# Moving work between steps of the time-mixing stage: which channel blocks use the GpSimd path, and where the next batch's statistics stand

**Profile.** How to read it: one execution, slowest core, us unless ns; L and a number is a source line. 1 busy time by engine, 2 the same in 40 slices (tenths; PEclk the granted TensorE clock), 3 DMA queues, 4 the chain that set the end, 5 groups by cost and what they waited for, 6 DMA issues and landing times.

```text
span 1163.7 us, 18834 instructions
## 1 busy us (share of the span) xinstructions
PE 1100.5 (95%) x5557; PEld 588.0 (51%) x5557; DVE 875.7 (75%) x1168; ACT 621.8 (53%) x958; POOL 468.2 (40%) x467
## 2 busy tenths in 40 slices
PE   3899898888899999999999999989999999999998
PEld 1677676677554444444444444434444444444443
DVE  6788998888887666465555555799887878878883
ACT  5699999997785333333333333355435454354430
POOL 2898889988012323232324244412111321113211
PEclk9999999999999999999999999999999999999999
DMA  7334555431199999989897979986767767677653
GB/s 289 146 148 158 201 216 209 156 140 73 76 223 260 299 315 301 288 252 298 240 295 221 302 222 292 262 310 237 260 246 274 286 236 260 244 277 281 241 190 108
DMA packets 196388, 271.55 MB, mean 233 GB/s; under 512 B 83024, under 2 KB 148608, under 8 KB 194560
## 3 DMA queue, kind: packets, MB, share of 16 engines
q1 hardware_dynamic: 196352, 271.12, 70.6%
HBM read 151.54 MB, written 100.66 MB: 217 GB/s over the span
## 4 chain that ended last, share of the span: by engine, by line
PE 70%; DVE 9%; issue 8%; ACT 5%; POOL 4%; DMA 2%; SPq 1%; ACTq 0%; DVEq 0%; POOLq 0%
PE psum L1782 28%; PE psum L1813 26%; PE psum L1726 4%; PE psum L1826 4%; DVE arena L1097 4%; PE psum L1630 2%; PE psum L1657 1%; PE psum L1634 1%; ACT arena L818 1%; DMA arena<-arena 1%; PE psum L1661 1%; DVE bns L1150 1%; POOL arena L636 1%; DVE mx L1186 1%; DMA arena<-h_spill 1%
## 5 line engine op out<-in xcount | busy, mean ns | idle before, releaser
L1782 PE MATMUL psum<-arena 128*128 128x512 bf16 x1776 | 383.6, 379 | 0.0
L1813 PE MATMUL psum<-arena 128*128 128x512 f16 x1520 | 331.2, 379 | 2.0 <-ACT arena L1062 1.2
L1782 PEld LDWEIGHTS psum<-arena 128*128 128x128 bf16 x1776 | 173.8, 98 | 209.3
L1024 ACT ACTIVATE arena<-psum,cols,sc 128x1024 f32<-128x1024 f32 x111 | 133.7, 1205 | 253.4 <-PE psum L1782 248.6
L1813 PEld LDWEIGHTS psum<-arena 128*128 128x128 f16 x1520 | 148.5, 98 | 182.1 <-ACT arena L1062 2.2
L1392 DVE TENSOR_REDUCE hmax<-arena 128x1024 f32 (+1 forms) x111 | 134.4, 1218 | 132.5 <-ACT arena L1024 132.1
L761 POOL TENSOR_TENSOR arena<-arena 128x1024 f32<-128x1024 f32 x32 | 86.0, 2698 | 285.6 <-DMA arena<-x_spill 279.5
L1045 ACT ACTIVATE arena<-arena,one 128x1024 f32<-128x1024 f32 x125 | 152.5, 1237 | 81.1 <-DMA arena<-h_spill 78.5
L1097 DVE TENSOR_TENSOR_SCAN arena<-dec,psum 128x511 f32<-128x511 f32 x126 | 145.8, 1200 | 0.0
L1474 DVE TENSOR_SCALAR arena<-arena 128x1024 f16<-128x1024 f32 x128 | 111.3, 873 | 39.7 <-ACT arena L1045 39.6
L592 POOL TENSOR_SCALAR arena<-arena,iw 128x1024 f32<-128x1024 f32 x32 | 35.8, 1119 | 172.9 <-DVE sc L1323 172.8
(11 more groups left out here) (172 smaller groups left out, 1318.2 us busy)
## 6 DMA issues: line engine op xcount, KB each, us to landing
arena<-h_spill SPq DMA_DIRECT2D x128, 512.0 KB, 4.5
h_spill<-arena SPq DMA_DIRECT2D x112, 512.0 KB, 4.3
arena<-in_L_ffn_w_dram SPq DMA_DIRECT2D x36, 512.0 KB, 4.8
arena<-in_ctx_dram SPq DMA_DIRECT2D x16, 1024.0 KB, 11.8
x_spill<-arena SPq DMA_DIRECT2D x8, 2048.0 KB, 6.6
arena<-x_spill SPq DMA_DIRECT2D x32, 512.0 KB, 5.3
out_dram<-arena SPq DMA_DIRECT2D x30, 512.0 KB, 2.7
arena<-in_x_dram SPq DMA_DIRECT2D x7, 2048.0 KB, 7.9
```

Of the source, the lines that this page charges most:

```text
L1024: nc.scalar.activation(HST[slot].rearrange("p (a s) -> p a s", a=2), psum[:, 2 * (slot % 2):2 * (slot % 2) + 2, :], ACT.Gelu, scale=sc1[:, ...
L1782: last = nc.tensor.matmul(bank(2 * (slot % 2) + h), W1S[jj][:, c, :], xqT(2 * tg_ + h)[:, c, :], start=(c == 0), stop=(c == NC - 1))
L1813: last = nc.tensor.matmul(bank(k), lhs[:, i, :], rhs[:, i, :], start=(i == 0 and not onto), stop=(i == KH - 1), skip_group_check=onto)
```

**Starting point.**

- median of 3 runs: 1165.59 us (1165.47 to 1166.45)
- profiled execution: 1165.47 us, span 1163.7 us
- busy, whole span: PE 95%, DVE 75%, ACT 53%, POOL 40%
- chain of waits, whole span: PE 70%, DVE 9%, issue 8%, ACT 5%, POOL 4%, DMA 2%
- costliest groups of the first stage: scans (L1097) 145.8 us, GpSimd's division (L652) 80.1, exp(k)·v (L636) 75.2
- period of a middle batch: about 33.4 us

**Task.**

```python
# x, ctx: (8, 512, 1024) f32;  C = 1024 channels, T = 512 steps
k = layernorm(x);  v = ctx
def step(carry, kv_t):            # per channel, over T
    aa, bb, pp = carry
    kt, vt = kv_t
    ww = u + kt
    q = max(pp, ww);  e1 = exp(pp - q);  e2 = exp(ww - q)
    y_t = (e1 * aa + e2 * vt) / (e1 * bb + e2)
    ww2 = pp + w                  # w = -exp(time_decay), u = time_first
    q2 = max(ww2, kt);  e1b = exp(ww2 - q2);  e2b = exp(kt - q2)
    return (e1b * aa + e2b * vt, e1b * bb + e2b, q2), y_t
x = x + tanh(g_xattn[0]) * scan(step)
x = x + tanh(g_ffn[0]) * quantised_ffn(layernorm(x), w1, b1, w2, b2)
```

**Change tried.** The steps on the GpSimd path become 0, 2, 5 and 7 in place of 2, 4, 6 and 7. The maximum over the squares of one tile of the batch before moves from VectorE's step 5 to step 4. VectorE's statistics of the next batch, one tile each in steps 0, 1 and 2, become one tile in step 0 and two in step 1. On ScalarE the sums of the next batch move from inside step 1 to the end of step 0, the squares from step 2 to step 1, the inverse root from step 3 to step 2. GpSimd forms the second pair of exp(k)·v of the next batch after the diagonal of step 6, where it had done so ahead of it.

```diff
-        BY_POOL = (2, 4, 6, 7)
+        BY_POOL = (0, 2, 5, 7)
...
         X2_SQUARE = {3: (0,), 4: (1,), 6: (2, 3)}
-        X2_MAX = {5: (0,), 6: (1,), 7: (2, 3)}
+        X2_MAX = {4: (0,), 6: (1,), 7: (2, 3)}
...
                 def batch(b, gen, gen_next, par, first, last):      # GpSimd
                     for s in range(NC):
-                        if s == 6 and not last:
-                            ekv(b + 1, gen_next, 1 - par, 0, (2, 3))
                         if not (last and s >= NC - 2):
                             diag(NC * b + s + 1, (s + 1) % NC)
                         if by_pool(s, last):
...
-                        if s == 5 and not last:
-                            ekv(b + 1, gen_next, 1 - par, 0, (0, 1))
+                        if s in (5, 6) and not last:
+                            ekv(b + 1, gen_next, 1 - par, 0, (2 * s - 10, 2 * s - 9))
...
-                def within(b, gen_next, par, s, first, last):      # ScalarE
+                def within(b, par, s, first, last):
                     def other():
                         if s == 0:
                             exp_k(b, par, 1, (2,))
                         elif s == 1 and not last:
-                            x_sums(b + 1, gen_next, 1 - par, ACT_TILES)
+                            x_squares(b + 1, 1 - par, ACT_TILES)
                         elif s == 2 and not last:
-                            x_squares(b + 1, 1 - par, ACT_TILES)
-                        elif s == 3:
-                            if not first:
-                                x2_mean(b - 1)
-                            if not last:
-                                x_rsqrt(b + 1, 1 - par)
+                            x_rsqrt(b + 1, 1 - par)
+                        elif s == 3 and not first:
+                            x2_mean(b - 1)
...
                         if s == 0:
                             exp_k(b, par, 1, (3,))
+                        if s == 0 and not last:
+                            x_sums(b + 1, gen_next, 1 - par, ACT_TILES)
...
-                        if s in DVE_TILES and not last:             # VectorE
-                            last_bn = x_bn(b + 1, gen_next, 1 - par, s)
-                            if s == DVE_TILES[-1]:
+                        if s < 2 and not last:
+                            for t in DVE_TILES[s:s + 1 + s]:
+                                last_bn = x_bn(b + 1, gen_next, 1 - par, t)
+                            if s:
                                 x_moments(last_bn, 1 - par, DVE_TILES)
```

More of the change, by code:

```diff
@@ L901, in batch @@
                         else:
-                            reciprocal(NC * b + s, s, within(b, gen_next, par, s, first, last))
+                            reciprocal(NC * b + s, s, within(b, par, s, first, last))
                         if s == 0:
                             exp_k(b, par, 1, (3,))
+                        if s == 0 and not last:
+                            x_sums(b + 1, gen_next, 1 - par, ACT_TILES)
                         if s in (4, 5) and not last:
```

**Forecast.** No engine alone was the bound; ScalarE's busy 31.05 us of a 33.40 us period set the ceiling. Gaining 0.9 us in each of 6 middle periods gives 5.4: 1165.6 - 5.4 = 1160.2 us, range 1152.5 to 1167.

**Outcome.** Run time went up by 0.98%.

| | before | after |
|---|---|---|
| median | 1165.53 us | 1176.29 us (1175.0 to 1177.2) |
| profiled execution | 1165.47 us, span 1163.7 us | 1176.73 us, span 1174.9 us |
| start of the first long run of feed-forward products (chain) | 371.60 us | 382.69 us |
| start of VectorE's statistics of the last middle batch | 223.91 us | 233.62 us |

The ratio is 1.0098 (95% interval 1.0084 to 1.0113): slower by 1%, 11 us. All of it is there when the long run of feed-forward products begins (382.69 - 371.60 = 11.1), and 9.7 of it by the last middle batch.

The account below looks back on a forecast made before the run.

Parts of the forecast that it names:

- balance as a ceiling: Recurrence stage: ScalarE's busy 31.05 us of a 33.40 us period taken as the limit, so at most 2.35 us a period to gain.
- hand-over loss: Recurrence stage: period time beyond ScalarE's 31.05 us, lost as ScalarE and VectorE starve in turn; 0.9 us a period counted on.
- the two tiles: VectorE's step 1: two tiles of statistics there, named as counting against the change, with no size given.
- the first batch: Start of the recurrence stage: the first batch, together with the last, was expected to come out about even.
- where the scaling goes: ScalarE: one scaling was said to move from the crowded end of the batch to step 0; no separate size.
- The wait of 1.95 us in step 6: VectorE waiting for ScalarE's scale_num; said to lose its cause there, as step 6 leaves the GpSimd path.
- GpSimd's wait for the inverse root: GpSimd waiting for ScalarE's root, 8.7 us in six periods; should end with the earlier root, mostly off the path.
- The rival that was named: Batch turn: scaling ahead of ScalarE's last reciprocal waits for transposes, exp(k)·v behind the diagonal; 0.9 us a period, 1171; slower 0.19.

**Why the prediction was wrong.**

The forecast was 1160.2 us, 5.4 faster; the time was 1176.29, 10.8 slower than the 1165.53 before.

**The main cause.** Two pieces of work were put in front of something that TensorE waits for. The first is the layer norm statistics of the next batch on VectorE: two tiles and the aggregates now stand between the scans of channel block 1 and those of block 2, where one tile stood. The second is on GpSimd: the addition of a numerator term (1.28 us) and the next diagonal (0.38 us) now stand ahead of the exp(k)·v products that the next batch's first transposes need. With the statistics back in their old steps and exp(k)·v ahead of both in the changed kernel, it took 1167.8 us, 0.19% over the kernel before in place of 0.98%. One alone gave less: with the statistics back 1172.1, with exp(k)·v ahead 1174.1. So some 9 of the 11 us go with the two together. TensorE's clock, which fell behind some of the longer waits, is part of that cost.

**The step that failed: balance as a ceiling.** The prediction took ScalarE's busy time, 31.05 us of a period of 33.40, as the bound, called the rest hand-over loss, and counted on 0.9 us of it, as the loads of the engines were close. The load of each engine hardly changed, and the period went to 34.7 us where the clock held. What set the period was the chain of waits through the engines, and it passed through VectorE's statistics. Moving the second tile and the aggregates onto it alone, in the kernel before, gave a period of 35.19 us where the clock held: 1.79 more, against 1.20 + 0.35 + 0.16 = 1.71 from the durations. The prediction named the two tiles, but gave them no price. It also put the first batch at nothing: VectorE's first statistics tile in the second batch began at 58.8 us in place of 56.4.

**A step that was misread: where the scaling goes.** The prediction said that one scaling leaves ScalarE's crowded end of the batch for step 0. In the program, ScalarE scales for a block one step ahead, so the scaling for block 0 is done in step 7 of the batch before. The old set has scalings in steps 5 and 6, the new one in 6 and 7: the end of the batch is as full as before. There GpSimd waited for the last reciprocal in the middle batches of the changed kernel, 1.6 us where the clock held and 2.2 to 3.2 where it fell; in the kernel before it did not wait there.

**Right in mechanism, no gain from it.** The wait of 1.95 us in step 6 has no cause left, but VectorE's waits for ScalarE's scaling added up to 22.2 us in six periods after, 19.5 before: steps 0, 5 and 7 took it over. GpSimd's wait for the inverse root went as said. That it mostly lay off the path fits a run too: with ScalarE's sums and squares alone moved, that wait grew from 8.7 to 11.4 us, and the time did not change (ratio 1.0006, interval 0.9993 to 1.0019).

**The rival that was named.** The other side of the forecast was a loop at the turn of the batch, 0.9 us each, 1171 us. Its symptom came: TensorE's wait for exp(k)·v went from 8.4 to 16.3 us in six periods, 2.7 each. Its cause was half right. GpSimd's queue had more put ahead of the product than the diagonal: in the new set of steps the addition of step 5 stands there too. The new steps alone, in the kernel before, cost 4.7 us by the medians (ratio 1.0037). The scaling's place ahead of the last reciprocal is the better one: with it moved behind, the kernel took 1205.8 us. Whether it costs anything where it stands is open.

**What the sum lacked: TensorE's clock.** In the kernel before, TensorE idled 1.2 us at six of the seven turns, and the eight transposes behind it took 1.09 us; at the first turn it idled 2.4 us, and the clock fell there too. In the changed kernel it idled 2.5 us at the first turn and 2.8 at the others. At two turns the transposes took 1.8 to 1.9 us, at one of them with a granted clock of 0.57 over 4 us, mostly its level of 1.2 GHz. The clock fell at four of the seven turns. In the profile only one of the five middle periods shows its price, 35.8 us against 34.7; two others with a fall took 34.8 as well. So in this trace most of the loss is the longer period at full clock. Other kernels show the clock's price more plainly. With the statistics moved alone, a period with a fall took 37.26 us and one without 35.19. With the statistics put back in the changed kernel, the runs at a granted clock of 0.995 or more took 1167.7 to 1169.5 us, those at 0.991 or less 1174.3 to 1177.3. The Trainium skill, page "TensorE: Matmul & The Clock Gate", section "Loop structure matters more than you think", says that a long wait for a transfer ahead of each matmul lets the engine fall to half rate. The trace agrees in part: here the waits were for other engines, and waits of the same length (2.8 us) came with and without a fall.

**The parts do not add up.** Alone in the kernel before, the statistics cost 1.80%, GpSimd's order with the earlier maximum 0.76%, the new steps 0.37%, ScalarE's sums and squares 0.06%, some 3.0% together; the whole change costs 0.98%. All but the new steps cost 1.44%, so the steps gave some back beside the others. A possible reason, argued and not shown: with the old steps, the moved product stands behind the addition of step 6 as well. How the late hand-overs share the chain in each kernel was not followed further, and the maximum was not tried alone. The 0.19% left is not explained by a run: the period was then still 34.1 us at full clock, 0.7 over 33.40, and GpSimd still waited 1.2 us for the last reciprocal of each middle batch.

**What to carry to other kernels.**

In a pipeline where all engines are about 90% busy, a balanced load is no bound and no promise: follow the chain of waits over one period and price what the edit puts on it, in the order of each engine's queue. Independent work belongs behind the instruction that hands over to another engine, not ahead of it. Check in the program in which step a moved piece really runs. Where TensorE already waits at a turn, ask what a longer wait may do to its clock, and price the matmuls that follow at either rate. Compare the periods with and without such a fall before calling it the cause.

**What was not expected of the hardware.**

Behind waits of TensorE of 1.2 to 1.6 us for exp(k)·v at the turn of a batch the eight transposes ran at full clock (1.09 us). Waits of 2.4 to 3.2 us were followed in many periods, at once or shortly after, by products at half rate: eight that took 1.89 us took 3.58, and eight transposes took 1.86 in place of 1.09. A longer wait thus cost its own time and, in some periods, up to 2.07 us more.

The length of the wait alone does not tell whether the fall comes. In the kernel with the new steps alone it came at all seven turns, behind waits of 2.4 us. In the changed kernel it came at four of seven, and waits of 2.8 us stood at turns with and without it. With the statistics moved alone, waits of 2.80 us stood in periods with and without it. With exp(k)·v alone put ahead, one fall came in the middle of a batch, where TensorE had idled 1.15 and then 0.67 us, and that period took 36.32 us in place of 34.5.
